# A four-layer transformer kernel on one core: the set-up block is dissolved into the engines' own streams, and the loads are put in the order of their use

**Trace summary.** The page is one execution under the profiler, slowest core; times in us unless marked ns, Lnnn a source line. Parts: engine busy times, 40 slices in busy tenths (PEclk is TensorE's granted clock), DMA queues, the critical chain, the costliest instruction groups (busy, mean ns, idle before and its releaser), DMA issues. The chain is left out here.

```text
span 1221.9 us, 37377 instructions
## 1 busy us (share of the span) xinstructions
PE 1141.4 (93%) x13196; PEld 817.5 (67%) x13196; DVE 962.4 (79%) x2399; ACT 815.8 (67%) x1794; POOL 598.4 (49%) x1131
## 2 busy tenths in 40 slices
PE   1599999999999999999999898999999999999985
PEld 1256676767777767677666666777777777777664
DVE  3478878888888788888886767888888899888853
ACT  1158777777777777777676655777777777777671
POOL 3333323323323333233233556777878777777661
PEclk9999999999999999999999989999999999999996
DMA  7545444343343434433434234444454555444400
GB/s 224 138 105 127 105 101 101 86 114 90 92 115 84 100 98 94 109 92 90 111 71 116 65 78 100 113 113 115 111 122 108 124 123 124 120 114 107 98 12 22
DMA packets 107356, 126.21 MB, mean 103 GB/s; under 512 B 15361, under 2 KB 95906, under 8 KB 97826
## 3 DMA queue, kind: packets, MB, share of 16 engines
q1 hardware_dynamic: 104352, 118.31, 40.3%
q10 hardware_dynamic: 2818, 5.51, 1.5%
HBM read 84.46 MB, written 37.75 MB: 100 GB/s over the span
## 5 line engine op out<-in xcount | busy, mean ns | idle before, releaser
L499 ACT ACTIVATE probs<-b 128x512 f32<-128x512 f32 x896 | 529.8, 597 | 306.0 <-PE b L934 302.7
L679 DVE TENSOR_REDUCE negmax<-a 128x2 f32<-128x512 f32 (+1 forms) x896 | 601.3, 682 | 145.2 <-PE a L913 139.9
L913 PE MATMUL a<-kstack,qstack 72*128 72x256 bf16 (+1 forms) x2048 | 354.6, 265 | 15.7 <-DMA kstack<-parts_scratch 12.1
L934 PE MATMUL b<-qstack,kstack 75*128 75x256 bf16 (+1 forms) x2048 | 345.1, 260 | 2.4 <-DMA qstack<-maxT 1.2
L913 PEld LDWEIGHTS a<-kstack,qstack 72*128 72x128 bf16 x2048 | 174.5, 99 | 126.5 <-DVE negmax L679 49.2
L957 PE MATMUL o<-probs,vpad 128*32 128x256 f32 (+1 forms) x4096 | 247.4, 359 | 0.3
L382 POOL TENSOR_SCALAR_AFFINE_SELECT probs<-probs 128x256 f32<-128x256 f32 (+1 forms) x384 | 189.1, 498 | 98.6 <-ACT probs L499 96.4
L934 PEld LDWEIGHTS b<-qstack,kstack 75*128 75x128 bf16 x2048 | 182.7, 98 | 28.4 <-ACT probs L499 4.1
L957 PEld LDWEIGHTS o<-probs,vpad 128*32 128x32 f32 x4096 | 109.5, 109 | 79.4 <-issue 16.4
L393 POOL TENSOR_TENSOR resid<-qk,parts 128x512 f32<-128x512 f32 x64 | 73.8, 1154 | 100.2 <-ACT parts L546 99.9
L910 PE MATMUL a<-mask,ident_bf 128*128 128x256 bf16 (+1 forms) x384 | 119.9, 312 | 1.2 <-DMA kstack<-parts_scratch 0.6
(11 more groups left out here) (134 smaller groups left out, 1730.5 us busy)
## 6 DMA issues: line engine op xcount, KB each, us to landing
qstack<-parts_scratch SPq DMA_DIRECT2D x192, 192.0 KB
kstack<-parts_scratch SPq DMA_DIRECT2D x192, 192.0 KB
parts_scratch<-parts SPq DMA_DIRECT2D x64, 384.0 KB, 2.6
parts_scratch<-parts SPq DMA_DIRECT2D x64, 128.0 KB, 2.5
out_dram<-x_sb SPq DMA_DIRECT2D x32, 128.0 KB, 7.1
qstack<-maxT SPq DMA_DIRECT2D x64, 24.0 KB
w_late<-in_w_late_dram ACTq DMA_DIRECT2D x1, 1345.0 KB, 20.3
f_down<-in_wa_down_dram SPq DMA_DIRECT2D x32, 32.0 KB
```

The source lines that it names most:

```text
L499: nc.scalar.activation(probs[:, layer.probs_at(it.n, c), :], bank_b[c % 2][:, :], ACT.Exp)\
L679: nc.vector.tensor_reduce(out=negmax[:, it.n % 2, qt, heads[0]:heads[-1] + 1], in_=bank_a[c % 2][:, :].rearrange("p (h k) -> p h k", k=key ...
L913: mm = nc.tensor.matmul(ps[:, i * keys:(i + 1) * keys], qstack[0:KROWS, it.n, h * T + qt * P:h * T + qt * P + P], kstack[0:KROWS, it.n, h ...
L934: mm = nc.tensor.matmul(bank_b[c % 2][:, i * nq:(i + 1) * nq], kstack[0:KROWS + MROWS, it.n, h * T + kt * P:h * T + kt * P + P], qstack[0: ...
```

**Timings so far.**

- median of 3 runs: 1217.83 us (1215.09 to 1230.99)
- profiled execution, own time: 1223.59 us
- its span: 1221.9 us
- TensorE busy: 1141.4 us, 93%
- VectorE busy: 962.4 us, 79%
- ScalarE busy: 815.8 us, 67%
- GpSimd busy: 598.4 us, 49%
- DMA: 126.21 MB, mean 103 GB/s

**Reference program.**

```python
x = x + attention(layernorm(x), w_in, b_in, w_out, b_out)     # 16 heads of 8, with biases
x = x + expert_ffn(layernorm(x), ...)   # base product + an adapter, chosen per batch by 8 reconstruction losses
x = x + causal_attention(layernorm(x), W_attn, W_proj)        # rotary positions, no bias
x = x + channel_mix(layernorm(x), W_r, W_k, W_v, mu_r, mu_k)  # sigmoid(r) * (relu(k) ** 2 @ W_v.T)
```

**Patch.** The set-up block is gone. SyncE loads x of batch 0, then of batches 1 to 3, then the rest of the first weights and the small tensors; ScalarE loads the identity, the constants, and the query and key weights of the first layer. Further x comes in pieces of four batches, and the late weights in two pieces, issued at the end of SyncE's steps. VectorE and TensorE make the tables at the ends of the first three steps, and GpSimd fills one stack with ones per step. New waits stand before the first use of each. The bias addition of GpSimd moves from position 5 of the step that normalises a batch to position 12 of the step that scores it. Core of the diff:

```diff
-         SPLIT=0, RSTD=3, BIAS=5, SINES=6, REST1=8, REST2=10, F_RSTD=12, M_RSTD=None, M_DELTA=None),
+         SPLIT=0, RSTD=3, BIAS=12, SINES=6, REST1=8, REST2=10, F_RSTD=12, M_RSTD=None, M_DELTA=None),
...
+            def load_x(i, first, count):
+                tiles = slice(first * NT, (first + count) * NT)
+                sp.dma_start(x_tiles[:, tiles, :], x_rows[:, tiles, :]).then_inc(x_loaded[i], 16)
+
+            def load_rest():
+                sp.dma_start(*columns("first", at_first("wd2"), at_first("ident"))).then_inc(rest_loaded, 16)
+                sp.dma_start(*columns("first", at_first("ones") + 1, at_first("expert_of") + 2 * E))\
+                    .then_inc(rest_loaded, 16)
...
+                sp.dma_start(*columns("first", at_first("l0_wv"), at_first("l0_wo"))).then_inc(v_weights_loaded, 16)
+
+            def load_late(i):
+                n = column["late"][0].shape[1]
+                sp.dma_start(*columns("late", i * n // NLATE, (i + 1) * n // NLATE)).then_inc(late_loaded, 16)
...
                 if S.item(PROJECT):
                     store_parts(S.item(PROJECT))
+
+                if -3 <= S.g < -3 + NB // PIECE - 1:
+                    piece = S.g + 4
+                    load_x(1 + piece, piece * PIECE, PIECE)
+                if -2 <= S.g < -2 + NLATE:
+                    load_late(S.g + 2)
+            load_x(0, 0, 1)
+            load_x(1, 1, PIECE - 1)
+            load_rest()
             steps(step)
...
-                    if p == at["BIAS"] and S.item(NORM) and not S.item(NORM).layer.causal:
-                        add_bias(S.item(NORM))
+                    if p == at["BIAS"] and S.item(SCORE) and not S.item(SCORE).layer.causal:
+                        add_bias(S.item(SCORE))
+                if S.g < FIRST_STEP + 3:
+                    ones_under_keys(S.g - FIRST_STEP + 1)
+
+            def ones_under_keys(n):
+                nc.gpsimd.memset(kstack[:, n, :].bitcast(F32), TWO_BF16_ONES).then_inc(filled, 1)
...
+            ones_under_keys(0)
+            pool.wait_ge(ident_loaded, 16)
             steps(step)
...
+            act.dma_start(*columns("first", at_first("ident"), at_first("ones") + 1)).then_inc(ident_loaded, 16)
+            act.dma_start(*columns("first", at_first("l0_wq"), at_first("l0_wv"))).then_inc(qk_weights_loaded, 16)
+            act.dma_start(*columns("first", at_first("l0_bq"), at_first("l0_bk") + 1)).then_inc(qk_weights_loaded, 16)
             steps(step)
...
-                if not it.layer.causal and it.b == X_FIRST:
-                    dve.wait_ge(loading["x_rest"], 16)
+                if not it.layer.causal and (it.b <= 1 or it.b % PIECE == 0):
+                    dve.wait_ge(x_loaded[0 if it.b == 0 else 1 + it.b // PIECE], 16)
...
-            dve.wait_ge(loading["x_first"], 16)
+                if S.g == FIRST_STEP:
+                    scale_and_round()
+                if S.g == FIRST_STEP + 1:
+                    square()
+                if S.g == FIRST_STEP + 2:
+                    weigh_moments()
...
+                if S.g == FIRST_STEP + 1:
+                    multiply_weights()
...
-        inner = ExitStack()
-        with inner:
...
-            block = inner.enter_context(nc.Block())
-            loads = [(packed["first"][:, :], a["w_first"])]
...
-            @block.sync
-            def _(sp):
-                sp.dma_start(*loads[0]).then_inc(loaded, 16)
-                sp.dma_start(x_t[:, 0:first, :], x_v[:, 0:first, :]).then_inc(loading["x_first"], 16)
-
-            @block.scalar
-            def _(act):
-                for dst, src in loads[1:]:
-                    act.dma_start(dst, src).then_inc(loaded, 16)
-
-                act.dma_start(x_t[:, first:, :], x_v[:, first:, :]).then_inc(loading["x_rest"], 16)
-                act.dma_start(packed["late"][:, :], a["w_late"]).then_inc(loading["late"], 16)
```

More of the change, by code:

```diff
@@ L16 @@
 MROWS = NPART
-X_FIRST = 4
+PIECE = 4
 EPS = 1e-5
@@ L167, with network @@
 )
-def network(nc, a, out, x_sb, loading, w, mem):
+def network(nc, a, out, x_sb, w, mem, column):
     NORM, PROJECT, LOAD, SCORE, CARRY, DONE = 5, 4, 3, 2, 1, -1
@@ L238, in network @@
         m_gated = sb("m_gated", [P, T])
+        bd2T_sq = sb("bd2T_sq", [P, E])
+        w2b2 = sb("w2b2", [P, 2, E])
+        w2b2_sum = sb("w2b2_sum", [P, 2])
+        bv = sb("bv", [P, 1])
+        bv_wide = sb("bv_wide", [P, P])
         bank_a = [bank("a0"), bank("a1")]
@@ L266, in network, with columns, at_first @@
         apart = sem("apart")
+        ident_loaded, qk_weights_loaded, v_weights_loaded, rest_loaded, late_loaded = map(
+            sem, ("ident_loaded", "qk_weights_loaded", "v_weights_loaded", "rest_loaded", "late_loaded"))
+        x_loaded = [sem(f"x{i}_loaded") for i in range(1 + NB // PIECE)]
+        values_padded, padded, filled, scaled, squared, products, tables, bo_ready = map(
+            sem, ("values_padded", "padded", "filled", "scaled", "squared", "products", "tables", "bo_ready"))
+        NREST, NLATE, NTABLES = 11, 2, 7
+        x_rows = a["x"].rearrange("(n p) d -> p n d", p=P)
+        x_tiles = x_sb[:, :].rearrange("p (n d) -> p n d", d=D)
+        def columns(part, lo, hi):
+            src, dst = column[part]
+            return dst[:, lo:hi], src[:, lo:hi]
+        def at_first(nm):
+            return column[nm][1]
         def steps(step):
@@ L305, in load_stacks @@
                     sp.wait_ge(old.layer.sig.b_scored, old.count(old.layer.NBC))
+                    sp.sem_inc(apart, 1)
+                else:
+                    sp.wait_ge(filled, it.place() + 1)
                     sp.sem_inc(apart, 1)
@@ L357, in store_parts @@
                                  parts[:, first:first + count, :]).then_inc(sig.parts_stored, 16)
+            def load_x(i, first, count):
[5 more added lines that the diff above has]
+                    .then_inc(rest_loaded, 16)
+                for nm in ("l0_wo", "l1_wo"):
+                    src, at = column[nm]
+                    W = src.shape[1]
+                    for g in range(2):
+                        rows = bass.AP(src.tensor, src.offset + at + g * P, [[16 * W, HD], [W, HD], [1, P]])
+                        sp.dma_start(w[nm + "_heads"][g * 64:(g + 1) * 64, :], rows).then_inc(rest_loaded, 16)
+                    if nm == "l0_wo":
+                        bias = bass.AP(src.tensor, src.offset + HD * W + at, [[0, P], [1, P]])
+                        sp.dma_start(w["l0_bo"][:, :], bias).then_inc(rest_loaded, 16)
+                row = a["l0_bv_row"]
+                sp.dma_start(bv[:, :], bass.AP(row.tensor, row.offset, [[1, P], [1, 1]])).then_inc(rest_loaded, 16)
+                for t in range(NT):
+                    sp.dma_start(w["bd1"][:, t, :], a["bd1_row"].partition_broadcast(P)).then_inc(rest_loaded, 16)
+                sp.dma_start(f_up[R + 1:R + 2, :], a["b_base"]).then_inc(rest_loaded, 16)
+                sp.dma_start(*columns("first", at_first("l0_wv"), at_first("l0_wo"))).then_inc(v_weights_loaded, 16)
+            def load_late(i):
+                n = column["late"][0].shape[1]
+                sp.dma_start(*columns("late", i * n // NLATE, (i + 1) * n // NLATE)).then_inc(late_loaded, 16)
             def step(S):
@@ L433, in add_bias @@
                 pool.sem_inc(apart, 1)
+                if it.b == 0:
+                    pool.wait_ge(bo_ready, 1)
                 tile = x_sb[:, it.rows()].rearrange("p (t d) -> p t d", t=NT)
@@ L441, in sines @@
                 if it.b == 0:
-                    pool.wait_ge(loading["late"], 16)
+                    pool.wait_ge(late_loaded, 16 * NLATE)
                 pool.wait_ge(sig.halves_swapped, it.count(2))
@@ L521, in move_q @@
                 act.wait_ge(sig.qk_in_psum, it.count())
+                if it.place() == 0:
+                    act.wait_ge(scaled, 1)
                 nc.scalar.activation(qk[:, 0, :], m1[:, 0:T], ACT.Identity, bias=it.layer.w["bq_scaled"][:, :],
@@ L722, in cosines @@
                 if it.b == 0:
-                    dve.wait_ge(loading["late"], 16)
+                    dve.wait_ge(late_loaded, 16 * NLATE)
                 last = it.before(1)
@@ L790, in f_moments @@
             def f_moments(f):
+                if f.b == 0:
+                    dve.wait_ge(tables, NTABLES)
                 dve.wait_ge(f_gram_in_psum, f.count())
@@ L890, in step, with scale_and_round @@
                         update(done)
-            dve.wait_ge(loading["x_first"], 16)
+                if S.g == FIRST_STEP:
[4 more added lines that the diff above has]
+                    weigh_moments()
+            def scale_and_round():
+                dve.wait_ge(qk_weights_loaded, 32)
+                nc.vector.tensor_scalar(w["l0_bq_scaled"][:, :], w["l0_bq"][:, :], float(HD) ** -0.5, None, ALU.mult)\
+                    .then_inc(scaled, 1)
+                dve.wait_ge(ident_loaded, 16)
```

(108 more changed lines are left out.)

8 lines of the change are left out of this document (7 added, 1 removed).

**Effect.** The kernel now needs 1.5% less time.

The changed kernel takes 1203.08 us (median of 6, 1202.04 to 1209.24), the kernel before beside it 1219.63 us (median of 6). The ratio is 0.9853, with a 95% interval of 0.9817 to 0.9889: 16.5 us less by the medians, 13.5 to 22.3 us by the interval: clear of noise, and under 2%. A later repeat of the same kernel gave a ratio of 0.9857 (0.9775 to 0.9938).

The account below looks back on a forecast made before the run. TensorE was taken to bound most of the span, so an earlier start shifts the end: 17.7 us less about 1.5 us gives about 16 us, 1217.8 - 16 = 1202 us, range 1195 to 1211 us.

Parts of the forecast that it names:

- The start: Start of the network: first statistics wait only for 128 KB of x, at 4 instead of 21.73 us, 17.7 us earlier.
- The tables in gaps off the chain: Filling steps: VectorE makes the tables in gaps behind batch 0's centring, so they do not delay its chain; no size given.
- About 1.5 us taken off, for x pieces in the queue and GpSimd's fills: Filling steps: x and late-weight pieces share the stores' and stack loads' queue, memsets lie between GpSimd's chain parts; costs 1.5 us.
- The strongest way to the other side: First eight steps: new pieces hold up stack loads by 3 us each, 24 us in all, giving about 1224 us.

Follow-up runs that it names:

- the kernel with the added products: Changed kernel plus 32 products that nothing reads, behind the chunks of first scores in steps -2 and -1: 1204.57 us, ratio 0.9833 to the kernel before.

**Why the prediction was right.**

The prediction was 1202 us, a range of 1195 to 1211 us, and a gain of 16 us; measured were 1203.08 us and 16.5 us, with an interval of 13.5 to 22.3 us. The mechanism was right. How near the sum came is in part luck: the interval is far wider than the 0.5 us between forecast and measurement.

**The main cause.** The kernel is faster since its first score product comes 17.57 us earlier (28.30 us instead of 45.87 us; 17.2 us in a second profile of the changed kernel), and TensorE is 99.6% busy between 100 and 200 us, so that what is gained in front of it is carried on: in that second profile the stores of parts of steps 0 and 5 both came 17.8 us earlier than before. Two things were changed for it at once, and each alone was worth little. With the set-up block kept, and only the later x and the late weights moved into the steps, the first score product came 5.3 us earlier and the kernel took 0.9972 of the time before (0.9944 to 1.0000). With the block dissolved, and x and the late weights issued at once behind the first loads, it came 5.0 us earlier, ratio 0.9982 (0.9951 to 1.0013). Together they give 17.6 us and 0.9853: with one wait gone, another that ended some 5 us before it set the first score product.

**The start.** The forecast took 21.73 us, the first statistics before, less 4 us, by which batch 0 of x was to have landed: 17.7 us. The statistics start at 3.91 us, 17.82 us earlier. The 4 us were an estimate below the one landing time at hand, 6.3 us for four times as much x; batch 0 landed 3.0 us after its issue at 0.8 us.

**The tables in gaps off the chain.** Right: they end at 25.42 us instead of 16.29 us, and TensorE stands waiting for the first stacks from 17.3 to 28.3 us.

**About 1.5 us taken off, for x pieces in the queue and GpSimd's fills.** The sum was near enough (17.82 us at the start, 16.5 us at the end), but the two terms were not sized singly, and the time can't check them. The part of the fills is real: a fill of 1.8 us in GpSimd held VectorE's two centrings of batch 0 for 1.86 us instead of 0.60 us, and the first store of parts came only 16.45 us earlier (16.24 us instead of 32.69 us). With the fills moved one step later the centrings took 0.60 us again, the parts were stored 1.2 us earlier and the first score product came 0.9 us earlier, though the kernel's time did not change measurably. The prediction had it that the fills lie between GpSimd's own parts of the chain; in fact they hit VectorE. What it did not have is that from the first store of parts to the first score product the changed kernel took 12.06 us and the one before 13.18 us, which gives 1.1 us back; why is not shown. For the pieces the two profiles of the changed kernel show nothing to take off: TensorE waited for no stacks after its first score product up to 160 us. In one execution of the variant with later fills it waited 3.5 us for stacks once, and there the cause is open.

The 2.2 us that the first profile loses in step 0 are not the pieces' cost. TensorE's products there ran at half the rate for 11.4 us, 7.2 us in the kernel before; in a repeat of the same changed kernel it was 6.4 us, and the step took 16.4 us instead of 18.8 us. With the late weights two steps later, 7.2 us and 17.0 us; with the block kept and the late weights in the same steps as in the changed kernel, 6.0 us and 16.2 us. The x pieces stand in all of these but the kernel before. So it differs between executions, and no effect of the change is seen in it.

**The strongest way to the other side** was that the pieces delay the stack loads by 3 us in each of the first eight steps. It did not come about: up to step -1 the store of parts was 17.9 us ahead of before, and steps 1 to 5 took as long as before (70.4 to 152.2 us against 86.1 to 168.0 us). That the order in the queue can eat most of the gain was true of another arrangement: with everything issued at once the first store of parts and the first stack loads stood behind 4.9 MB, and of the 17.8 us of the earlier start 5.0 us were left at the first score product.

**Not run alone:** the move of GpSimd's bias addition, which is part of the change. Steps 1 to 5 took 81.8 us with it and 81.9 us without, and the variant with everything issued at once, which has it too, shows no gain that can be told.

**What to carry to other kernels.**

Where a kernel starts behind a block that every engine must leave, read what each engine does at its end: here ScalarE left last because the issue of a transfer was held for 13.8 us behind 3.5 MB of x, and 5 us before it ended the next wait, the tables. Take away all the waits that end near one another, or expect no more than the distance to the next: 5.3 us and 5.0 us singly, 17.6 us together. Order the loads in one queue by first use, and leave bulk behind the first stores and loads of the chain: issued ahead of them it held SyncE for 13.56 us, and then the first stack loads were issued 8.8 us after the store instead of 3.0 us.

**What the runs showed of the hardware.**

**TensorE's rate.** A pair of score products of 256 columns takes about 0.63 us in the filling steps of the profiles of before and after, and 0.38 us later, the two levels of 1.2 and 2.4 GHz. The change stands in the middle of step 0 of the changed kernel:

```profile
65.66 0.64 PE L1053 MATMUL a<-kstack,qstack 72*128 72x256 bf16 x2
66.09 0.46 PE L1076 MATMUL b<-qstack,kstack 75*128 75x256 bf16 x2
66.39 0.38 PE L1053 MATMUL a<-kstack,qstack 72*128 72x256 bf16 x2
```

The granted clock does not show it there: it reads 1.00 in the stretch before the rise. In three other profiles the rate rose in a filling step, fell and rose again in step 0, and there the same column follows it from the fall on: 0.50 from 52 to 68 us in the kernel with the added products, and 0.50 before the second rise with the late weights two steps later and in the repeat. In these profiles the column is right only from its first recorded change on, and the lengths of products are the safer sign.

What TensorE did before each change, by the records: before the rise in step 0 it was busy for all of the 11.40 us (changed kernel) and 7.20 us (before) of the low stretch. Before the early rise with the late weights two steps later it was busy for 5.72 of 6.37 us, and before the fall there for 1.95 of 2.77 us. With the added products it was busy for 9.83 of 12.00 us (36 to 48 us) before the fall, and then at the lower rate for 16 us (52 to 68 us) in which it was busy for 3.98 to 4.00 of every 4 us. No rule for the moment of a change comes out of these rows. The Trainium skill (TensorE: Matmul & The Clock Gate, Part 1: The HAM clock gate) has the half rate as the default, which activity lifts, and warns that the trace's own events of it can be unreliable. The start at the half rate and the clock column agree with both; how long the rate stayed low under a busy TensorE is not explained by it.

**The granted clock in the second half.** Between two stores of parts that stand six steps apart, the same two in every profile, from 623 to 641 us on, the profiles differ by 11 us (mean granted clock from 640 to 770 us): 124.3 us at a mean granted clock of 0.99 (repeat of the changed kernel), 127.7 us at 0.96 (before), 129.2 us at 0.95 (changed kernel), 133.5 us at 0.91 (x at once), 135.3 us at 0.89 (added products). Of the 8.1 us between the spans of the changed kernel's two profiles (1206.5 and 1198.4 us) 4.9 us arise here and 2 us in step 0. So one profile's span says little about a change of 1%. The slowest run of the repeat, 1214 us, was not profiled.

**GpSimd's fill holds VectorE.** Two scalings of 128x128 float32 took 1.86 us under a fill and 0.60 us without it; they end with the fill, at 8.07 us against 7.92 us. Another, 0.23 us in the set-up block before, took 2.35 us: it started under a subtraction of GpSimd and ended just after the fill that followed it.

```profile
21.88 1.15 POOL L464 TENSOR_TENSOR parts<-resid,parts 128x512 bf16<-128x512 f32 x1 [0.74 <-ACT parts L633]
...
22.50 2.35 DVE L1017 TENSOR_SCALAR moment_weights<-w_first 128x128 f32<-128x128 f32 x1
22.97 1.80 POOL L556 MEMSET kstack<- 128x2048 f32 x1
```

The Trainium skill (SBUF — State Buffer, Who interferes with whom) says that a `tensor_scalar` in a two-port mode and a GpSimd instruction contend for one pair of ports, and the loser is blocked for the whole instruction. The measurement agrees, for a fill that only writes; in which mode the scalings ran no row shows.

**A held issue.** The issue of the late weights (1345 KB) behind 3.5 MB of x held ScalarE for 13.8 us; from SyncE, in two pieces behind the same x, it held that engine for 13.56 us. With less in the queue the issue of a 672 KB piece took 0.7 us, and in one execution 3.76 us.
